# Four layers of adapters and convolutions: W2's sums and the first down piece moved ahead, PSUM banks and layer 1 reordered, half of layer 0's mixing products on GpSimd

## The edit

1. GpSimd makes W2's sums after the first half's gates instead of after both halves and layer 2's mixing matrix, and it begins the first up piece only when both halves of layer 2's input are split. TensorE's products with the sums and ScalarE's copy of them stand ahead of `do_z(2)` and what follows.
2. ScalarE rounds the first down piece in layer 2, around `keep_z(2)`, where it did so after layer 3's turned convolution.
3. Windows, convolution and back-transposes get other banks, by layer. In layer 3 the second half's windows no longer wait for the first half's `add_context`. The second half of layer 1's convolution lies in banks 0, 1, 6, 7 instead of 4 to 7.
4. Layer 1: both `do_feat` of the first half come before the second half's windows, the gates are turned after two of the three shifts of the convolution, `do_delta(0)` comes ahead of `do_back(0, 2)`, and ScalarE and VectorE follow that order. ScalarE keeps the convolution's fourth part before it splits the first half of the residual.
5. GpSimd makes the mixing products of the second half for layer 0; VectorE made both. ScalarE's `x_high(0)` comes before `w0_high(1)`.

```diff
@@ -260,17 +261,17 @@
-        def win_ps(q):
-            return psum[:, (q + 2) % T, :].rearrange("p (b m) -> p b m", b=NB)
-        def conv_bank(h, g):
-            return ((0, 1, 4, 5), (4, 5, 6, 7))[h][g]
-        def conv_ps(h, gp):
-            first_bank = conv_bank(h, 2 * gp)
+        def win_ps(layer, q):
+            return psum[:, ((2, 3, 0, 1), (2, 3, 2, 3))[layer][q], :].rearrange("p (b m) -> p b m", b=NB)
+        def conv_bank(layer, h, g):
+            return ((0, 1, 4, 5), (0, 1, 6, 7) if layer == 0 else (0, 1, 4, 5))[h][g]
+        def conv_ps(layer, h, gp):
+            first_bank = conv_bank(layer, h, 2 * gp)
             return psum[:, first_bank:first_bank + 2, 0:BP * P].rearrange("p g (b m) -> p g b m", b=BP)
...
@@ -279,13 +280,17 @@
-        def back_ps(u):
-            return psum[:, (u + 2) % T, :].rearrange("p (s b c) -> p s b c", s=S, c=2 * CG)
-        def back_part(u, g, b):
-            return psum[:, (u + 2) % T, :].rearrange("p (s q b g o) -> p q s b g o", s=S, q=G, b=BP, g=2)[:, :, :, b, g, :]
+        def back_bank(layer, u):
+            return psum[:, ((2, 3, 0, 1), (6, 7, 6, 7))[layer][u], :]
+        def back_ps(layer, u):
+            return back_bank(layer, u).rearrange("p (s b c) -> p s b c", s=S, c=2 * CG)
+        def back_part(layer, u, g, b):
+            return back_bank(layer, u).rearrange("p (s q b g o) -> p q s b g o", s=S, q=G, b=BP, g=2)[:, :, :, b, g, :]
...
@@ -451,6 +456,9 @@
                                     ALU.subtract).then_inc(a_lo, 1)
+            pool.wait_ge(loaded["mix_a"], 16)
+            pool.wait_ge(att_kept, 1)
+            mixing_products(nc.gpsimd, 0, 0, slice(HT, T)).then_inc(prod0_ready, 1)
             for q in range(S):
...
@@ -471,13 +479,15 @@
+            pool.wait_ge(gated_done, 1)
+            link(nc_sum(w_sum[:], raw[:, W2, 0], raw[:, W2, 1], ALU.add))
+            link(nc_sum(w_sum[:], w_sum[:], raw[:, W2, 2], ALU.add))
+            nc_sum(w_sum[:], w_sum[:], raw[:, W2, 3], ALU.add).then_inc(w2_summed, 1)
             pool.wait_ge(gated_done, HALVES)
...
             mixing_matrix(nc.gpsimd, 2)
-            link(nc_sum(w_sum[:], raw[:, W2, 0], raw[:, W2, 1], ALU.add))
-            link(nc_sum(w_sum[:], w_sum[:], raw[:, W2, 2], ALU.add))
-            nc_sum(w_sum[:], w_sum[:], raw[:, W2, 3], ALU.add).then_inc(w2_summed, 1)
             small_low(B2S, *small_b2)
+            pool.wait_ge(x2_lo, 2 * HALVES)
             for n in range(up_piece(0), PIECES):
...
@@ -588,38 +598,39 @@
-            def do_turn(h, ready):
-                pe.wait_ge(ready, S * (h + 1))
-                if h:
-                    pe.wait_ge(conv_based, GP if ready is x1_done else T + GP)
+            def do_turn(layer, h):
+                pe.wait_ge((x1_done, x3_done)[layer], S * (h + 1))
+                if h and layer == 0:
+                    pe.wait_ge(conv_based, GP)
                 for b in range(h * HB, (h + 1) * HB):
-                    last = nc.tensor.transpose(win_ps(b // NB)[:, b % NB, :], res[:, b * G:(b + 1) * G].rearrange("p g s c -> p (g s c)"),
+                    last = nc.tensor.transpose(win_ps(layer, b // NB)[:, b % NB, :], res[:, b * G:(b + 1) * G].rearrange("p g s c -> p (g s c)"),
                                                ident)
...
-            def do_conv(layer, h):
+            def do_conv(layer, h, shifts=range(SHIFTS)):
...
                 pe.wait_ge(win_kept, T * layer + HT * (h + 1))
-                for d in range(SHIFTS):
+                for d in shifts:
                     for g in range(G):
...
                             b = h * HB + BP * pair
-                            last = product(psum[GR * pair:GR * (pair + 1), conv_bank(h, g), 0:BP * P]
+                            last = product(psum[GR * pair:GR * (pair + 1), conv_bank(layer, h, g), 0:BP * P]
                                            .rearrange("p (b m) -> p b m", b=BP),
...
                                            d == 0, d == SHIFTS - 1)
-                last.then_inc(convolved, 1)
+                if SHIFTS - 1 in shifts:
+                    last.then_inc(convolved, 1)
...
                     for b in range(BP):
-                        last = nc.tensor.transpose(back_part(u, g, b), conv_base(u % GP)[:, g, b], ident)
+                        last = nc.tensor.transpose(back_part(layer, u, g, b), conv_base(u % GP)[:, g, b], ident)
                 last.then_inc(conv_turned, 1)
...
@@ -696,13 +707,14 @@
             do_feat(0)
-            do_turn(1, x1_done)
             do_feat(1)
-            do_conv(0, 1)
+            do_turn(0, 1)
+            do_conv(0, 1, range(2))
             do_gated_turn(0)
-            do_back(0, 2)
+            do_conv(0, 1, range(2, SHIFTS))
             pe.wait_ge(small_split, B1S)
             do_delta(0)
+            do_back(0, 2)
             do_back(0, 3)
...
@@ -755,12 +767,13 @@
             do_z(1, (1,))
+            pe.wait_ge(w2_summed, 1)
+            pe.wait_ge(a2_summed, 1)
+            pe.wait_ge(x2_done, S)
+            do_sums(range(S + 1))
             do_z(2)
...
             spread_bias2(6)
-            pe.wait_ge(w2_summed, 1)
-            pe.wait_ge(a2_summed, 1)
-            do_sums(range(S + 1))
             pe.wait_ge(mix_ready, HALVES + 1)
...
@@ -773,10 +786,10 @@
             do_mix2(1, range(S))
-            do_turn(0, x3_done)
+            do_turn(1, 0)
             do_adapters(1)
             do_conv(1, 0)
-            do_turn(1, x3_done)
+            do_turn(1, 1)
             do_back(1, 0)
...
@@ -882,8 +895,8 @@
             w0_high(0)
+            x_high(0)
             w0_high(1)
-            x_high(0)
             w0_high(2)
...
@@ -916,11 +929,9 @@
             small_high("lora", *small_b1)
+            piece_high(up_piece(0), range(3))
             keep_conv(0)
             keep_conv(1)
-            piece_high(up_piece(0), range(3))
-            keep_win(0, 2)
-            keep_win(0, 3)
...
@@ -941,11 +952,13 @@
             keep_feat(0)
+            keep_win(0, 2)
+            keep_win(0, 3)
             exp_gates(0)
...
             keep_conv(2)
+            keep_conv(3)
             split_x2(0)
-            keep_conv(3)
             keep_feat(1)
...
@@ -963,11 +976,13 @@
             keep_z(1)
+            keep_sums()
             small_high("lora", *small_b2)
             piece_high(up_piece(0), range(3, S))
+            piece_high(down_piece(0), range(2))
             keep_z(2)
             keep_spread2(6)
-            keep_sums()
+            piece_high(down_piece(0), range(2, S))
             split_midT(0)
...
@@ -976,11 +991,10 @@
                 act.wait_ge(conv_turned, T + u + 1)
-                nc.scalar.copy(tokens_of(act2["hi"][:], u), back_ps(u)).then_inc(conv3_hi, 1)
+                nc.scalar.copy(tokens_of(act2["hi"][:], u), back_ps(1, u)).then_inc(conv3_hi, 1)
...
                 conv3_high(u)
-            piece_high(down_piece(0))
             piece_high(up_piece(1))
...
@@ -1089,7 +1103,10 @@
                 ts = slice(HT * h, HT * (h + 1))
-                link(mixing_products(nc.vector, 0, 0, ts))
+                if h:
+                    dve.wait_ge(prod0_ready, 1)
+                else:
+                    link(mixing_products(nc.vector, 0, 0, ts))
                 link(nc.vector.tensor_reduce(agg[:, ts], prod[:, ts], AXX, ALU.add))
...
@@ -1191,8 +1208,8 @@
             gates(0)
+            split_gated(0)
             add_context(0, 2)
-            split_gated(0)
             add_context(0, 3)
...
```

More of the change, by code:

```diff
@@ L222, in program @@
         agg2_ready, prod2_ready, bias_added = sem("agg2_ready"), sem("prod2_ready"), sem("bias_added")
+        prod0_ready = sem("prod0_ready")
         w2_summed, a2_summed = sem("w2_summed"), sem("a2_summed")
@@ L655, in _ @@
                 if k == S - 1:
-                    do_turn(0, x1_done)
+                    do_turn(0, 0)
                 for n in range(3):
@@ L894, in keep_win @@
                 act.wait_ge(turned, T * layer + q + 1)
-                nc.scalar.copy(win[:, quad(q), 1:P + 1], win_ps(q)).then_inc(win_kept, 1)
+                nc.scalar.copy(win[:, quad(q), 1:P + 1], win_ps(layer, q)).then_inc(win_kept, 1)
             def piece_high(n, chunks=range(S)):
@@ L910, in keep_conv @@
                 act.wait_ge(conv_turned, u + 1)
-                nc.scalar.copy(tokens_of(conv_all, u), back_ps(u)).then_inc(conv_kept, 1)
+                nc.scalar.copy(tokens_of(conv_all, u), back_ps(0, u)).then_inc(conv_kept, 1)
             small_high("later", *small_a2)
@@ L1132, in add_context @@
                     dve.wait_ge(conv_turned, T * layer + u - 1)
-                nc.vector.tensor_tensor(conv_base(gp), conv_ps(h, gp),
+                nc.vector.tensor_tensor(conv_base(gp), conv_ps(layer, h, gp),
                                         ctxb[:, layer, h, 2 * BP * gp:2 * BP * (gp + 1)]
@@ L1237, in split_conv @@
                 dve.wait_ge(conv3_hi, u + 1)
```

(2 more changed lines are left out.)

## What the kernel has to compute

```python
# x: (128, 32, 512)
def L0_cond(x, c):            # L2_cond is the same with its own weights
    h = gelu(c @ W0 + b0); h = gelu(h @ W1 + b1)
    att = softmax(h @ W2 + b2)                              # 8 kernels to mix
    agg_w = einsum('bk,koi->boi', att, weight[..., 0])
    return einsum('boi,bih->boh', agg_w, x) + (att @ bias_k)[:, :, None]
def L0_ffn(x):                # x W^T + bias + low-rank updates
    return einsum('bsd,od->bso', x, W) + bias + sum_e(w[e] * (x @ A[e].T) @ Bf[e].T)
def L1_cond(x, c):            # grouped convolution, 9 taps, 4 groups; L3_cond is the same
    return conv1d(x, weight, pad=4, groups=4) + (c @ c_weight.T)[:, :, None] + bias
def L1_ffn(x):                # router: the best 2 of 4 experts, softmax, rank 16
    gates = softmax(top2(x @ router_w.T))
    return sum_e(gates[e] * (x @ A[e].T) @ B[e].T) * 4
def L2_ffn(x):                # x weight^T + bias + the adapter of this batch
    return x @ weight.T + bias + (x @ A[adapter].T) @ B[adapter].T
def L3_ffn(x):                # 512 -> 2048 -> 512
    return gelu(x @ inter_w + inter_b) @ output_w + output_b
x = x + L0_ffn(L0_cond(x, cond)); x = x + L1_ffn(L1_cond(x, cond))
x = x + L2_ffn(L2_cond(x, cond)); x = x + L3_ffn(L3_cond(x, cond))
```

## Baseline

| profiled execution | |
|---|---|
| its own time | 188.81 us |
| span of the slowest core | 187.0 us (the others 184.8 to 186.2) |
| PE, TensorE matmul, busy | 166.6 us (89%) |
| PEld, TensorE weight load, busy | 138.4 us (74%) |
| DVE, VectorE, busy | 62.5 us (33%) |
| ACT, ScalarE, busy | 68.8 us (37%) |
| POOL, GpSimd, busy | 66.5 us (36%) |

### Profiler output for the unedited kernel

How to read it: one execution, slowest core, us unless ns; L and a number is a source line. 1 busy time by engine, 2 the same in 40 slices (tenths; PEclk the granted TensorE clock), 3 DMA queues, 4 the chain that set the end, 5 groups by cost and what they waited for, 6 DMA issues and landing times.

```text
span 187.0 us, 3371 instructions; the slowest of 8 cores (184.8 to 187.0 us)
## 1 busy us (share of the span) xinstructions
PE 166.6 (89%) x1425; PEld 138.4 (74%) x1425; DVE 62.5 (33%) x139; ACT 68.8 (37%) x130; POOL 66.5 (36%) x63
## 2 busy tenths in 40 slices
PE   7999989986799999799106999999999999999992
PEld 7758879864799997699005788888888888888881
DVE  2189825248643685450007011101111101111133
ACT  3422804563366212446074026325272450122200
POOL 2030992930097700019965002808246090000000
PEclk9999999999999999999855799999999999999999
DMA  6999982000004260000552500050320000000014
GB/s 160 267 304 316 317 277 79 5 4 0 4 2 124 103 224 4 4 0 2 202 182 86 207 0 0 0 224 4 133 91 0 0 0 4 0 0 0 0 56 168
DMA packets 4254, 16.61 MB, mean 89 GB/s; under 512 B 528, under 2 KB 1552, under 8 KB 2960
## 3 DMA queue, kind: packets, MB, share of 16 engines
q1 hardware_dynamic: 3888, 16.00, 25.5%
q10 hardware_dynamic: 352, 0.40, 0.6%
HBM read 15.35 MB, written 1.05 MB: 88 GB/s over the span
## 4 chain that ended last, share of the span: by engine, by line
PE 80%; DVE 6%; ACT 4%; DMA 3%; POOL 3%; issue 2%; DVEq 0%; POOLq 0%
PE psum L487 77%; DMA piece_raw<-in_pieces 3%; POOL piece_lo L444 3%; PE psum L597 2%; ACT piece_hi L907 2%; PE psum L622 1%; DVE residual L1185 1%; DVE turned_lo L1189 1%; DVE hidden_lo L1251 1%; ACT turned_hi L937 1%; ACT windows L895 1%; DVE residual L1119 0%; DVE rows L1256 0%; DVE conv_with_context L1133 0%; PE psum L684 0%
## 5 line engine op out<-in xcount | busy, mean ns | idle before, releaser
L444 POOL TENSOR_TENSOR piece_lo<-piece_raw,piece_hi 128x512 fp32r<-128x512 f32 x36 | 45.8, 1311 | 57.8 <-ACT piece_hi L907 57.8
L1251 DVE TENSOR_TENSOR hidden_lo<-scratch,hidden_hi 128x512 fp32r<-128x512 f32 x16 | 12.8, 811 | 80.7 <-ACT hidden_hi L997 80.7
L487 PE MATMUL psum<-hidden_hi,piece_hi 128*128 128x512 f32 x64 | 26.3, 412 | 10.2 <-DVE hidden_lo L1251 10.2
L992 ACT ACTIVATE scratch<-psum,later_pack 128x512 f32<-128x512 f32 x16 | 11.0, 690 | 50.3 <-PE psum L487 49.9
L487 PE MATMUL psum<-hidden_hi,piece_lo 128*128 128x512 f32 x64 | 26.2, 410 | 0.0
L487 PE MATMUL psum<-hidden_lo,piece_hi 128*128 128x512 f32 x64 | 26.2, 410 | 0.0
L487 PE MATMUL psum<-turned_hi,piece_hi 128*128 128x512 f32 (+1 forms) x104 | 24.8, 352 | 1.1 <-issue 1.1
L487 PE MATMUL psum<-turned_hi,piece_lo 128*128 128x512 f32 (+1 forms) x104 | 23.6, 343 | 0.0
L487 PE MATMUL psum<-turned_lo,piece_hi 128*128 128x512 f32 (+1 forms) x104 | 23.6, 342 | 0.0
L487 PEld LDWEIGHTS psum<-hidden_hi,piece_hi 128*128 128x128 f32 x64 | 12.5, 196 | 13.7 <-issue 10.6
L907 ACT CAST piece_hi<-piece_raw 128x512 fp32r<-128x512 f32 x36 | 19.6, 621 | 7.4 <-DMA piece_raw<-in_pieces 7.4
(11 more groups left out here) (148 smaller groups left out, 205.5 us busy)
## 6 DMA issues: line engine op xcount, KB each, us to landing
piece_raw<-in_pieces SPq DMA_DIRECT2D x9, 1024.0 KB, 5.8
merge_pack<-in_merge SPq DMA_DIRECT2D x2, 512.0 KB, 5.6
rows<-in_xr SPq DMA_DIRECT2D x1, 1024.0 KB, 9.8
piece_raw<-in_w SPq DMA_DIRECT2D x2, 512.0 KB, 11.3
residual<-in_x SPq DMA_DIRECT2D x2, 512.0 KB, 13.4
lora_pack<-in_lora SPq DMA_DIRECT2D x1, 512.0 KB, 18.6
out<-rows SPq DMA_DIRECT2D x2, 256.0 KB, 2.0
first_pack<-in_first SPq DMA_DIRECT2D x1, 268.0 KB, 2.8
```

The costliest lines, as they stand in the source:

```text
L444: last = nc.gpsimd.tensor_tensor(part["lo"], raw[:, n % RAW_SLOTS, q], part["hi"].bitcast(F32), ALU.subtract)
L487: return nc.tensor.matmul(dst, lhsT, rhs, start=start, stop=stop)
L992: nc.scalar.activation(hidden[:, f % 2], up_ps(f), ACT.Gelu_apprx_tanh, bias=later[:, LATER["interb"]][:, f:f + 1]).then_inc(gelu, 1)
L1251: nc.vector.tensor_tensor(hid["lo"][:, slot], hidden[:, f % 2], hid["hi"][:, slot].bitcast(F32), ALU.subtract).then_inc(hid_lo, 1)
```

## Measured

The kernel now needs 8.1% less time.

The changed kernel takes 174.32 us (median of 4 runs, 173.61 to 175.52), against 189.78 us for the kernel before beside it. The ratio is 0.9193, with a 95% interval of 0.9132 to 0.9254: faster by 15.5 us. The profiled execution took 174.93 us, with a span of 173.1 us on its slowest core, core 7 (the others 170.0 to 171.8 us).

What follows compares the result with a forecast made beforehand. TensorE, busy for 89% of the span, was taken to bound the kernel by its products and standstills. The terms 9.6 + 2.9 + 1.4 + 1.0 = 14.9 us came off 189.74, giving 174.8 us, between 172.3 and 179.0.

Steps and rivals of the forecast that it cites:

- The wait: Ahead of the first down product TensorE waits 10.2 us; splitting the first down piece in layer 2 takes off 9.6 us.
- The low clock behind the wait: After the pause the clock is granted at 0.50 for 4.40 us and 0.82 for 4.00 us; 2.9 us goes.
- Layer 3's second windows: Layer 3's windows no longer wait for add_context, which saves 1.4 us of the 1.5 us wait.
- Layer 1: Gates start sooner and delta precedes the back-transposes, saving 1.0 us of the 1.8 us wait for the kept convolution.
- The step that failed: In layer 1, the second half's gates on VectorE follow the first half's residual; only 1.0 of 1.8 us counted.
- Layer 0's mixing products: The mixing products moved to GpSimd were counted as nothing.
- The side on which it would have been slower: First down piece late behind GpSimd's new wait, VectorE slowed, TensorE idle at layer 1's second windows: 191.0 us; slower 0.03.

## Looking back

### Why the prediction was right, and which of its terms were off

The forecast was 174.8 us, as 9.6 us of wait, 2.9 of clock, 1.4 of layer 3's windows and 1.0 of layer 1; the kernel took 174.32 us.

The main cause of the outcome is that the first down piece is rounded and split in layer 2. Before, ScalarE rounded it behind layer 3's convolution, GpSimd split it after that, only then could the second down piece load into its slot, and ScalarE had that one to round ahead of the first gelu; TensorE stood still for 9.2 to 10.2 us. With W2's sums and the first down piece moved ahead, and nothing else of the change, the kernel took 178.61 us beside 189.97, and the stretch from layer 3's last two add_contexts to the end fell from 106.2 to 94.05 us, as in the whole change. With the rounding alone put back into its old place in the changed kernel, a wait of 10.3 us was back and two runs took 186.03 and 187.51 us.

- The wait, forecast at 9.6 us off: right. It was 9.9 us in the median of the cores, and nothing of it stayed. The forecast left 0.6 us of it. Before, the first hidden_lo took 1.5 us beside GpSimd's split; now it took 0.77 us and ended as the up products did.
- The low clock behind the wait, forecast at 2.9 us from the stretches at 0.50 and 0.82: the mechanism was right and the size a little high. With products put into the pause the clock stayed at 1.00 and the stretch from the first hidden_lo to the end fell from 88.64 to 86.06 us, so 2.6 us; the time fell by 2.0 us, between 1.1 and 2.9. In the change itself the stretch from the first down product to the end fell by 2.4 us, from 86.99 to 84.59. Over the 10.2 us in which TensorE stood still on core 4 the granted clock was 0.62 in the mean, and for 4.4 us behind them it was 0.50, the lower of its two levels, 1.2 GHz. The Trainium skill says the same in TensorE: Matmul & The Clock Gate, section "What's actually happening": idle time puts the clock at half rate and sustained products release it. The trace agrees.
- Layer 3's second windows, forecast at 1.4 us: right, 1.5 us between the first and the second windows, with and without the other part of the change, of which the next stage took back 0.1.
- Layer 1, forecast at 1.0 us: mis-sized. From the first windows to the second half's features the cores took 16.98 us instead of 18.59, so 1.6 us less; the first features alone say little, as the change puts them ahead of the second windows. The step that failed is that the second half's gates would not come much earlier. On core 4 they began 17.4 us after the first windows, where it had been 18.9. Gates, delta, the kept convolution and the banks were changed together, and no run says which of them gave how much.
- Layer 0's mixing products, counted as nothing: that was right only as a sum of two opposite terms. The half on GpSimd cost 0.35 us, beside it a cast of 128x8 took 0.90 us instead of 0.17, and x_high(0) ahead of w0_high(1) gave 0.2 us (15.46 to 15.25 us in the kernel before with the banks, the orders and layer 3's windows changed, and both halves on VectorE).
- Left out: GpSimd now splits two pieces beside layer 2's work on VectorE instead of one, and that stage grew by 0.3 us, 8.92 to 9.25. With the down piece rounded, and so split, late again it was 8.86 us. The rows below show how.
- The side on which it would have been slower, the first down piece held behind GpSimd's new wait for both halves of layer 2's input, did not come: that wait ends near 57 us, GpSimd begins the first up piece at 58.97 us where it had been 59.09, and TensorE first reads that piece past 75 us. Layer 1's second windows did make TensorE wait 0.7 us, as that side had it, inside a stretch that became 1.6 us shorter.
- The total came nearer than its terms. Against the forecast the wait gave 0.3 us more and layer 1 gave 0.6 more, the clock gave 0.3 to 0.5 less, and layer 2 and the start took 0.5 us that had been put at nothing. These nearly cancel, and that is luck. The stages add up to 14.5 us; the time fell by 15.5, and the rest was not traced; how the slowest core starts differs by more than that.

The mask of layer 2's first mid product on core 4, an operation of VectorE that reads two operands in SBUF, then the residual sums and the split of the masked product, before:

```profile
62.59 0.53 DVE L1207 TENSOR_TENSOR conv_with_context<-conv_with_context,adapter_chosen 48x256 f32<-48x256 f32 x1
63.04 1.64 DVE L1113 SCALAR_TENSOR_TENSOR residual<-psum,weight_sums,residual 128x256 f32<-128x256 f32 x4
64.72 0.42 DVE L1214 TENSOR_TENSOR midT_split<-conv_with_context,midT_split 48x256 fp32r<-48x256 f32 x1
```

After:

```profile
60.87 1.09 DVE L1224 TENSOR_TENSOR conv_with_context<-conv_with_context,adapter_chosen 48x256 f32<-48x256 f32 x1
61.89 1.64 DVE L1130 SCALAR_TENSOR_TENSOR residual<-psum,weight_sums,residual 128x256 f32<-128x256 f32 x4
63.56 1.07 DVE L1231 TENSOR_TENSOR midT_split<-conv_with_context,midT_split 48x256 fp32r<-48x256 f32 x1
```

The instruction of GpSimd's split that was running when the mask started, before and after:

```profile
61.55 1.28 POOL L444 TENSOR_TENSOR piece_lo<-piece_raw,piece_hi 128x512 fp32r<-128x512 f32 x1
```

```profile
60.40 1.29 POOL L449 TENSOR_TENSOR piece_lo<-piece_raw,piece_hi 128x512 fp32r<-128x512 f32 x1
```

GpSimd split a piece beside the mask in both kernels. What differs is when the mask started: before, 0.24 us ahead of the end of GpSimd's instruction, after, 0.82 us ahead of it. In both it ended 0.28 us behind that end, and so on all eight cores. The second piece's split is new beside midT_split, which took 1.07 us instead of 0.42; the second mask took 0.55 instead of 0.42. Together the three took 1.3 us more, and part of that went into 0.6 us for which VectorE had stood still in this stage. With the down piece split late the mask took 1.07 us as well, but midT_split 0.42, and the stage did not grow: so it is the second piece's split that lengthens it. The residual sums, which take one operand from PSUM, took 1.64 us in both, and 1.66 with GpSimd at rest. The Trainium skill, SBUF — State Buffer, section "Who interferes with whom", has this rule: a VectorE operation with two inputs in SBUF contends with a GpSimd operation that reads SBUF, one with a single SBUF input outside the 2-port perf modes does not. The rows agree on both halves of it.

What stays open: the time is the slowest core's, and cores differ by 2 to 5 us in how their start goes (late copies of att, from 10.3 to 15.6 us over the traces, and 2.8 to 7.0 us from the context's bias to layer 1's first windows). No run isolated what causes these. They move the slowest core, and the ratios of single parts carry an interval of about 1%.

### What to carry to other kernels

Where transfers go through few slots, follow a long wait back through every engine that must release the slot: here the transfer took 5.8 us, but the cure was to move one rounding of 2.2 us more than 20 us ahead, into layer 2, and to move the last reader of the slot ahead of it. Price a pause of TensorE with the low clock behind it. When work is moved to GpSimd, look up what VectorE does beside it: here one tiny cast in a chain lost 0.73 us where the product taken off VectorE was worth 0.69.

### What the runs showed of the hardware

- The products in the pause need not be useful: 36 of ones by ones (72 in the trace) in 8.2 us held the granted clock at 1.00 through a wait, and the kernel with them was faster by 2.0 us (1.1 to 2.9).
- A VectorE cast of 8 columns took 0.90 us instead of 0.17 beside a GpSimd product of 1.28 us, while that product took no longer than the same kind elsewhere (1.28 to 1.30 us): in these rows the delay fell on the one that came second.
- VectorE's operations with two SBUF inputs did not slow down in proportion beside GpSimd's back-to-back operations on SBUF: in layer 2 and at layer 3's start, those that were lengthened ended a fixed time behind the end of the GpSimd instruction that was running when they started, 0.28 us for 48x256 and 0.55 us for 128x512, on all eight cores. So the same mask took 0.53 us in one kernel and 1.09 in the other. GpSimd paid too: its instruction behind the mask took 1.47 us instead of 1.28.
